# Residual of a recurrent block added by an identity product on TensorE and copied by ScalarE

## What was changed

VectorE's addition of the output projection to x is taken out. TensorE now runs one more product per tile of 128 tokens, the identity times x (128 x 256, f32), accumulated into the same PSUM bank as the output projection, and ScalarE copies the sum to x: at p = 53 and 55, where VectorE added at p = 51 and 53. Of the z projections, which stood at p = 51, 53, 55 and 57, the first three go to 52, 54 and 56.

```diff
--- before.py
+++ after.py
@@ -681,6 +681,12 @@
             eng.wait_ge(front_done, k + 1)
             eng.activation(sz[:, e % 2, :, m * P:(m + 1) * P], bank(k).rearrange("p (t q) -> p t q", t=TS), ACT.Copy)\
                 .then_inc(taken[k % NF], 1)
+
+        def take_out(e, o):
+            k = use_out(e, o)
+            eng.wait_ge(front_done, k + 1)
+            t = tile_of(e, 2 * o)
+            eng.activation(sh.x[:, t:t + 2, :], bank(k).rearrange("p (t d) -> p t d", t=2), ACT.Copy).then_inc(taken[k % NF], 1)
 
         def gate_z(f):
             for t in range(TS - 2, TS):
@@ -775,10 +781,14 @@
                     copy_z(f, (p - 57) // 2)
             if p in (40, 42):
                 copy_gated(g, (p - 40) // 2)
+            elif g and p in (53, 55):
+                take_out(g - 1, (p - 53) // 2)
             elif g and p in (9, 11):
                 copy_gated(g - 1, 2 + (p - 9) // 2)
         for m in (2, 3):
             copy_gated(SEGS - 1, m)
+        for o in range(2):
+            take_out(SEGS - 1, o)
 
     def vector(eng):
         def statistics(f, t):
@@ -807,13 +817,6 @@
             eng.wait_ge(z_ready, g + 1)
             tiles = sz[:, g % 2, :, m * P:(m + 1) * P]
             eng.tensor_tensor(tiles, ps[:, Y + q, :].rearrange("p (t q) -> p t q", t=TS), tiles, ALU.mult).then_inc(gated, 1)
-
-        def add_out(e, o):
-            k = use_out(e, o)
-            eng.wait_ge(front_done, k + 1)
-            t = tile_of(e, 2 * o)
-            tiles = sh.x[:, t:t + 2, :]
-            eng.tensor_tensor(tiles, tiles, bank(k).rearrange("p (t d) -> p t d", t=2), ALU.add).then_inc(taken[k % NF], 1)
 
         def weigh(u):
             eng.wait_ge(scanned, u + 1)
@@ -858,13 +861,9 @@
                     aggregate(f + 1)
                 elif p == 44:
                     shifts(f + 1)
-            if g > 0 and p in (51, 53):
-                add_out(g - 1, (p - 51) // 2)
         weigh(SEGS * UNITS - 1)
         for q in range(2):
             gate(SEGS - 1, 1, q)
-        for o in range(2):
-            add_out(SEGS - 1, o)
         for o in range(2):
             wait_taken(eng, use_out(SEGS - 1, o))
         eng.memset(rem[:, 0, 0:1], 0.0).then_inc(x_done, 1)
@@ -940,7 +939,8 @@
             for t in range(2):
                 for m in range(M):
                     mm = eng.matmul(bank(k)[:, t * D:(t + 1) * D], sz[:, e % 2, 2 * o + t, m * P:(m + 1) * P],
-                                    w_out[:, m, :], start=m == 0, stop=m == M - 1)
+                                    w_out[:, m, :], start=m == 0, stop=False)
+                mm = eng.matmul(bank(k)[:, t * D:(t + 1) * D], sh.ident, sh.x[:, tile_of(e, 2 * o + t), :], start=False, stop=True)
             mm.then_inc(front_done, 1)
 
         def skip_path(g, half, q):
@@ -985,8 +985,8 @@
                     x_projection(f)
                 elif p in (38, 40, 42, 44):
                     dt_projection(f, (p - 38) // 2)
-                elif p in (51, 53, 55, 57):
-                    z_projection(f, (p - 51) // 2)
+                elif p in (52, 54, 56, 57):
+                    z_projection(f, (52, 54, 56, 57).index(p))
             if p in (34, 36):
                 turn_gated(g, (p - 34) // 2)
             elif g > 0 and p in (3, 5):
```

## The computation

```python
def _mamba(x, in_w, cw, cb, xw, dtw, dtb, A_log, Dp, ow):
    xz = x @ in_w
    u, z = jnp.split(xz, 2, axis=-1)
    ...                                   # causal convolution over 4 taps, silu
    dbl = u @ xw
    dt = jax.nn.softplus(dbl[..., :DT_RANK] @ dtw + dtb)
    Bm = dbl[..., DT_RANK:DT_RANK + D_STATE]
    Cm = dbl[..., DT_RANK + D_STATE:]
    A = -jnp.exp(A_log)
    y = _selective_scan(u, dt, A, Bm, Cm, Dp)
    y = y * jax.nn.silu(z)
    return y @ ow

def _forward(x, ...):
    for i in range(N_BLOCKS):             # 4
        h = _layer_norm(x, norm_w[i], norm_b[i])
        h = _mamba(h, ...)
        x = x + h
    return _layer_norm(x, fn_w, fn_b)
```

## Where the time went without the edit

| | PE | PE weights | DVE | ACT | POOL |
|---|---|---|---|---|---|
| whole span 4439.6 us, busy us | 3552.8 | 2300.0 | 2931.8 | 2080.3 | 1942.0 |
| 700 to 820 us, busy us of 120 | 96.48 | 62.96 | 115.07 | 85.43 | 99.17 |
| 820 to 940 us, busy us of 120 | 96.25 | 62.58 | 112.25 | 88.55 | 102.50 |

### Its profile

One profiled execution on the slowest core, in us unless ns is written; L12 is line 12 of the kernel. 1 busy time (PEld: TensorE's weight loads), 2 busy tenths in 40 slices (PEclk: granted clock), 3 DMA queues, 4 the chain that ended last, 5 costly groups with the idle time before them and its releaser, 6 DMA issues. The chain is left out here.

```text
span 4439.6 us, 51755 instructions
## 1 busy us (share of the span) xinstructions
PE 3552.8 (80%) x16912; PEld 2300.0 (52%) x16912; DVE 2931.8 (66%) x4817; ACT 2080.3 (47%) x3681; POOL 1942.0 (44%) x1944
## 2 busy tenths in 40 slices
PE   6778777887888878758966888797479999777998
PEld 3455555554555555444433333786234444666898
DVE  3999999999999999983566663312455552255333
ACT  5777676767676777633342454121114444122100
POOL 5888887888888888841011111112401110001310
PEclk8888898888888888768977899799779999987999
DMA  4555555555555555520015320464532310000000
GB/s 121 147 143 151 141 154 142 148 148 146 146 148 150 146 149 145 151 79 21 0 54 79 51 36 21 138 198 137 137 94 49 49 34 10 17 0 20 10 24 29
DMA packets 317211, 417.64 MB, mean 94 GB/s; under 512 B 102881, under 2 KB 149532, under 8 KB 316700
## 3 DMA queue, kind: packets, MB, share of 16 engines
q1 hardware_dynamic: 313212, 404.29, 35.1%
q0 software_dynamic: 3744, 10.23, 0.8%
HBM read 377.62 MB, written 34.34 MB: 93 GB/s over the span
## 5 line engine op out<-in xcount | busy, mean ns | idle before, releaser
L847 DVE TENSOR_TENSOR_SCAN psum<-psum,arena 128x512 f32<-128x512 f32 x896 | 1116.5, 1251 | 40.0 <-issue 16.8
L573 POOL TENSOR_TENSOR arena<-arena 128x512 f32<-128x512 f32 x1024 | 1090.8, 1097 | 46.4 <-DVE psum L847 46.3
L974 PE MATMUL psum<-base,arena 128*128 128x128 f32 x4096 | 696.6, 312 | 371.0 <-DVE arena L822 369.9
L974 PEld LDWEIGHTS psum<-base,arena 128*128 128x128 f32 x4096 | 534.6, 159 | 651.1 <-DVE arena L822 527.9
L743 ACT ACTIVATE psum<-arena 128x512 f32<-128x512 f32 x1024 | 701.2, 689 | 354.5 <-DVE arena L822 337.6
L822 DVE TENSOR_TENSOR arena<-psum,arena 128x512 f32<-128x512 f32 x896 | 607.8, 678 | 25.3 <-PE psum L974 24.6
L1269 DVE TENSOR_REDUCE arena<-psum 128x1 f32<-128x512 f32 (+3 forms) x768 | 403.2, 555 | 192.5 <-PE psum L1332 131.0
L1223 POOL TENSOR_SCALAR_AFFINE_SELECT arena<-arena 128x256 f32<-128x256 f32 x256 | 104.0, 408 | 828.6 <-ACT arena L1248 502.0
L1358 PE MATMUL psum<-arena 128*32 128x512 f32 (+7 forms) x1536 | 385.6, 511 | 18.8 <-DVE arena L1297 11.9
L1244 ACT ACTIVATE arena<-psum 128x1024 f32<-128x1024 f32 (+3 forms) x256 | 216.9, 862 | 260.8 <-PE psum L1397 171.9
L1329 PE MATMUL psum<-arena 96*128 96x512 bf16 (+3 forms) x768 | 262.7, 362 | 60.2 <-DVE arena L1269 45.5
(11 more groups left out here) (343 smaller groups left out, 6189.3 us busy)
## 6 DMA issues: line engine op xcount, KB each, us to landing
arena<-mb_bc_rows SPq DMA_DIRECT2D x512, 512.0 KB, 4.8
arena<-L_ffn_w SPq DMA_DIRECT2D x79, 512.0 KB, 5.4
arena<-f_parts SPq DMA_DIRECT2D x96, 128.0 KB, 7.1
arena<-l_parts SPq DMA_DIRECT2D x96, 128.0 KB, 6.9
l_v<-arena SPq DMA_DIRECT2D x16, 512.0 KB, 3.5
arena<-l_v SPq DMA_DIRECT2D x32, 256.0 KB, 4.4
f_parts<-arena SPq DMA_DIRECT2D x24, 256.0 KB, 2.4
l_parts<-arena SPq DMA_DIRECT2D x24, 256.0 KB, 2.3
```

The lines of the kernel that those rows point to most:

```text
L573: eng.tensor_tensor(drive[:, u % RD, :], dtu[:, g % 2, m, :], bc_sb[:, v % RB, 0, :], ALU.mult)\
L847: eng.tensor_tensor_scan(states_of(u), state(u), drive[:, u % RD, :], first, ALU.mult, ALU.add).then_inc(scanned, 1)
L974: mm = eng.matmul(ps[:, Y + k % 2, t * P:(t + 1) * P], hc[:, k % RW, t * P:(t + 1) * P], sh.ident, is_transpose=True, start=False, stop=of ...
```

## A guess before measuring

The prediction took VectorE to bound the recurrent stage, busy 112 to 117 us of each 120. Even segments +1.5 us, odd ones -4 us and the end +1 us gave about -2 us: 4450 us, range 4430 to 4466.

## Timing with the edit

The edit hardly moved the run time (-0.44%).

The changed kernel took 4442.06 us (median of 22 runs, 4433.32 to 4464.95), the kernel before 4461.44 us beside it (22 runs, 4441.08 to 4480.59). The ratio is 0.9956, with a 95% interval of 0.9944 to 0.9968. The medians lie 19.4 us apart.

A forecast was written before the change was run, and what follows sets the result against it.

The forecast's parts named there:

- The sum over the stage: Recurrent stage: seven even segments +1.5 us, eight odd ones -4 us, the end +1 us, together about -2 us.
- An even segment gains nothing, because ScalarE has no lead there: Even segments, p = 53 to 55: ScalarE's slack is 0.2 to 0.4 us, so each gains nothing or loses about 0.2 us.
- An odd segment keeps 0.5 us of 1.36, because ScalarE waits for the later output projection: Odd segments: ScalarE has more lead, but the second output projection ends about 1.6 us later; gain 0.5 us of 1.36.
- The end of the stage loses 1 us to the added products: End of the recurrent stage: the added products cost about 1 us there.

## Looking back

### Why the forecast time held and the sum behind it did not

The prediction was 4450 us, with about -2 us from the change: VectorE is the busiest engine of the recurrent stage and loses 32 additions of 0.68 us, two in each of 15 segments and at the end. But the time was to be taken back by the engines beside it, with nothing to be gained in even segments, 0.5 us in odd ones, and 1 us lost at the end of the stage. The measured time, 4442.06 us, is 8 us from the forecast, and that is partly luck: the forecast started from a median of three, 4453.07 us, 8.4 us below the median of 22, and of a change of 19.4 us it foresaw 2.

- **The cause of the measured gain.** 5.0 of the 19.4 us between the medians arise in the recurrent stage, from which the additions went: cut out and run alone it went from 1977.86 to 1972.85 us. The larger rest is left, by subtraction, for the code behind the stage, which the change does not touch. What varies there is the granted TensorE clock. Two executions of the kernel before, whose stages ended within 2.6 us of each other, differ by 30.7 us behind the stage: TensorE was busy 2010.3 us and 2042.8 us with the same products. In one stretch of these, 96 products took 26.3 us at a granted clock of 1.00 and 49.3 us at 0.50. Long executions are rarer with the change: in the two batches in which both whole kernels ran, 31 of 45 executions of the kernel before took more than 4455 us and 3 of 34 of the changed one (5 of 34 more than 4450, which allows for the 5 us of the stage). That the changed kernel meets the low clock less often is the reading of these counts. No trace shows it: only one execution above 4455 us was traced, one of the kernel before, and the other whole traces, of either kernel, all ran the 96 products at full clock. The Trainium skill, "TensorE: Matmul & The Clock Gate", section "What's actually happening", says that the gate's observation is free-running and does not restart with a kernel; that two executions of one kernel part after starts within 0.04 us fits this, and does not show it.

- **The step of the prediction that failed.** It took the rest of the kernel as a constant. It was the larger term: 7 to 14 us of the 12 to 19 us measured in the two batches, by what is left over when the 5 us of the stage are taken off. The sum over the stage was off by less, and its terms (which add up to -1.5 us, rounded to -2) can be set beside the two traces of the stage alone: -4.6 us for the odd segments (forecast -4), -0.3 for the even ones (forecast +1.5) and -0.8 for the end (forecast +1). One segment can differ by more than 2 us between two traces of one kernel (segment 1 of the kernel before: 119.1 and 116.5 us), so only the groups say something.

- **What moves the odds is not settled.** With only the other segments changed and the last segment's end as before, none of 12 executions was above 4455 us, against 10 of 17 of the kernel before beside them, and the ratio was 0.9955 (0.9932 to 0.9977). So the identity products at the end are not needed. With only the last segment's end changed it was 1 of 12 against 15 of 23, but the ratio, 0.9984 (0.9965 to 1.0004), is not clear of no change. If the count is trusted, the shorter segments are not needed either. That some shift of the program against the clock's own observation is enough is only argued. A program moved in time without any part of the change in it was not tried, so it stays open whether any other rebuilding would have done the same.

- **"An even segment gains nothing, because ScalarE has no lead there": right.** In the traces of the stage alone the even segments 2 to 14 took 115.30 us on average before and 115.26 after, and the whole traces agree (114.9 to 115.1 us with the old segments, 114.8 to 115.3 with the changed ones). The waits stand where they were expected: VectorE waits 0.35 and 0.79 us for ScalarE's decays of the units p = 53 and 54 of the 64 in a segment, for which it had not waited before. But ScalarE is not the only bound. With its copies cut from 0.58 to 0.155 us the unit of p = 53 got 0.43 us shorter, and the segment stayed at 115.26 us.

- **"An odd segment keeps 0.5 us of 1.36, because ScalarE waits for the later output projection": the size was near by luck, the reason half of it.** The odd segments 3 to 13 went from 121.17 to 120.86 us on average in the stage alone; the whole traces have 121.2 to 121.4 us with the old segments and 120.8 to 120.9 with the changed ones. But from p = 51, where the additions stood, to the end of the segment it was 23.67 us before and 23.63 after: of the 1.17 us freed there nearly nothing is kept, and the 0.3 us come from earlier units, for which the forecast had no term. In segments 5 and 13 ScalarE stood up to 2.8 us before its copy and VectorE lost 1.3 us behind it, as said. In segments 3, 7 and 11 ScalarE waited only 0.6 us, and VectorE was ahead until p = 62, where it caught up with GpSimd, which works there without a gap: the softplus of the next segment between its drives and, in these three segments alone, 1.5 us of skip weights for the next block. The unit took 3.55 to 3.57 us, against 1.78 to 2.36 before. With that softplus cut to an eighth for two channel groups it took 1.78 us in all three, before the change and after it, and from p = 51 on the odd segments took 23.48 us before the change and 22.53 after: 0.95 us kept. The prediction had not counted GpSimd, which is busy 80% of the stage.

- **But GpSimd is not the one bound either.** With its load cut by 105 us, the stage took 1969.91 us before the change and 1967.77 us after it: 2.1 us apart, not the 9 or more of a time that gets through. The even segments lost 0.4 us from p = 51 on (22.36 to 22.77 us), the odd segments 3, 9 and 13 still lost time to ScalarE, and the end of the stage took 1.9 us more after the change than before it. In the stage with the whole softplus VectorE had 18.4 us less work, but 12.2 us more idle time, so that the span fell by 6.2 us in the traces. With ScalarE's copies shortened, VectorE lost later in the segment what it gained. That each engine relieved leaves the next is what these runs suggest; no run relieved two at once.

- **"The end of the stage loses 1 us to the added products": right in kind, and outdone by the clock.** From the last scan to the end of the stage took 17.07 us before and 16.31 after, in the stage alone. Two mixed kernels take this apart. With only the end changed it was 18.70 us, with only the segments changed 14.68. So the added products and the copies cost 1.6 us behind the old segments and behind the changed ones. The changed segments took 2.4 us off the same end, because its products met a higher clock: the 32 products of the last projection took 9.54 us at a mean granted clock of 0.75 behind the old segments and 7.14 us at 1.00 behind the changed ones. The prediction had no term for that. All three traces of the kernel before have 17.06 or 17.07 us there, and all three of the changed kernel 16.31 or 16.32.

### What to carry to other kernels

In this stage, work taken off the busiest engine was worth no more than the lead of the engines that it waits for next. Where four engines are busy 69 to 92%, ask for each of them how far ahead it is at that very place, down to the next point where all meet. A gain of less than half a per cent, in a kernel whose time behind the change hangs on the granted clock, is to be measured with the changed stage cut out: there four executions separated 5.0 us, where 22 whole ones mixed it with a term up to three times as large. Even there the end of the stage met another clock, so an added cost of 1.6 us looked like a gain of 0.8. A profile is one draw of such a kernel: look at its own time beside the median before it is compared with another.

### What the runs showed of the hardware that was not expected

The same program, at a granted clock of 0.50 just before in both executions, ran the same 96 products from 2236.8 us on at 1.00 in one and at 0.50 in the other, and ended 28.2 us apart (4439.6 and 4467.8 us). The low clock held there through 50.5 us in which TensorE was never idle. At the end of the stage the clock came out alike in every trace of one program (17.06 or 17.07 us from the last scan to the end in three traces of the kernel before), and changed with what ran ahead of it (14.68 us with the segments changed alone). An identity product of 128 x 256 in f32 cost 0.385 us on average in a busy stage, and a PSUM to SBUF copy of 128 x 512 in f32 on ScalarE 0.585 us, less than the addition of the same size on VectorE (0.678 us).
